# First attention of a decoder kernel: queries and keys projected turned, rotated and split on full tiles, and placed by DMAs

## The diff under test

The projection now has query and key dims on the partitions. Five units of 128 partitions by 512 columns take the place of the eight token tiles: one for the queries of each batch (two halves of eight heads by 256 tokens) and one, unit 1, for the keys of all batches. The half-head swap of the rotation is a ScalarE copy between partitions, the sums of squares are small matmuls, the scales are widened on GpSimd and turned back on TensorE. The pieces are full tiles, and 30 DMAs on SyncE's queue write each piece into the 16 rows of each slot that wants it. The stack transposes and the copies behind them are gone, as are 28 idle matmuls. The sums of absolute weights, the thresholds that come from them and the turning of Wo move from the front into the back. The late weight loads are issued after two of the four small DMAs of row maxima. The core of the diff:

```diff
+        Q_SLOTS = {"hi": (0, 1, 2), "mid": (3, 4), "lo": (5,)}
+        K_SLOTS = {"hi": (1, 3, 5), "mid": (2, 4), "lo": (0,)}
+        KEYS = 1
+        PIECE = {"hi": 0, "mid": 1, "lo": 2}
...
+        def restack0(eng, u, part):
+
+            eng.wait_ge(A[0][part], u + 1)
+            for slot in (K_SLOTS if u == KEYS else Q_SLOTS)[part]:
+                if u == KEYS:
+                    to = Kh0[slot:STK:PIECES].rearrange("p h b s -> p (h b s)")
+                else:
+                    to = Qh[slot:STK:PIECES, u - 1 if u else 0].rearrange("p h s -> p (h s)")
+                eng.dma_start(to, piece0(u, part)).then_inc(restacked0(u), 16)
...
             early_loads(sp)
+            for u, part in ((0, "hi"), (KEYS, "hi"), (0, "mid"), (0, "lo"), (KEYS, "mid"), (KEYS, "lo"), (2, "hi"), (2, "mid"),
+                            (2, "lo"), (3, "hi"), (3, "mid"), (3, "lo"), (4, "hi"), (4, "mid"), (4, "lo")):
+                restack0(sp, u, part)
+            mrow_dmas(sp, 0, 0)
+            mrow_dmas(sp, 0, 1)
             late_loads(sp)
-
-            for b in range(B):
-                mrow_dmas(sp, 0, b)
+            mrow_dmas(sp, 0, 2)
+            mrow_dmas(sp, 0, 3)
...
+            pool.wait_ge(w["ident"], LOADS["ident"])
+            pool.tensor_copy(rope_wide[:, :, :, :].rearrange("p a b (d h) -> p (a b) d h", h=8),
+                             rope[:, :, :, :].rearrange("p a b d -> p (a b) d").unsqueeze(3).to_broadcast([P, 4, HD, 8]))\
+                .then_inc(ones_set, 1)
+
...
+            def widen_scales(u):
+
+                pool.wait_ge(A[0]["scales"], 1 if u < 3 else 2)
+                for m in range(2):
+                    c0 = scale_columns(u) + 16 * m
+                    last = pool.tensor_copy(scales_wide[u][:, m].rearrange("p k (d h) -> p k d h", h=8),
+                                            qrs[:, c0:c0 + 16].rearrange("p (k h) -> p k h", k=2).unsqueeze(2)
+                                            .to_broadcast([P, 2, HD, 8]))
+                last.then_inc(A[0]["widened"], 1)
+
+            def low(u):
+
+                pool.wait_ge(A[0]["mid"], u + 1)
+                pool.tensor_tensor(piece0(u, "lo").rearrange("p (m s) -> p m s", m=2), left0[u],
+                                   piece0(u, "mid").rearrange("p (m s) -> p m s", m=2), ALU.subtract).then_inc(A[0]["lo"], 1)
+
+            for u in range(3):
+                widen_scales(u)
+            low(0)
+            low(KEYS)
+            widen_scales(3)
+            widen_scales(4)
+            for u in range(2, UNITS):
+                low(u)
...
+                def squares_and_swap(u):
+
+                    act.wait_ge(a["proj"], u + 1)
+                    nc.scalar.activation(squares[u], unit0(u), ACT.Square).then_inc(a["squared"], 1)
+                    if u >= 3:
+
+                        act.wait_ge(a["swap_read"], u - 2)
+                    copy(swapped_u[u % 3][0:64], unit0(u)[64:P])
+                    copy(swapped_u[u % 3][64:P], unit0(u)[0:64]).then_inc(a["swapped"], 1)
+
+                def values_out():
+
+                    act.wait_ge(a["v_proj"], 1)
+                    copy(V1[:, :, 0:KV0, 0:HD], bank(5).rearrange("p (t h d) -> p t h d", t=TT, d=HD)).then_inc(a["v_ready"], 1)
+
+                def high(u):
+
+                    act.wait_ge(a["scaled"], u + 1)
+                    copy(piece0(u, "hi").rearrange("p (m s) -> p m s", m=2), turned_u[u]).then_inc(a["hi"], 1)
+
+                def middle(u):
+
+                    act.wait_ge(a["rem"], u + 1)
+                    copy(piece0(u, "mid").rearrange("p (m s) -> p m s", m=2), left0[u]).then_inc(a["mid"], 1)
...
                 if L == 0:
-                    act.wait_ge(ones_set, 3)
-                    for tt in range(3):
-                        values_and_squares(tt)
-                    evac_xT(0, 2, 4)
-                    values_and_squares(3)
-
-                    abs_sums()
-                    values_and_squares(4)
-                    values_and_squares(5)
-                    hi_part(0)
-                    values_and_squares(6)
-                    values_and_squares(7)
-                    hi_part(1)
-                    mid_part(0)
-                    mid_part(1)
-                    evac_stacks(0)
-                    hi_part(2)
-                    hi_part(3)
-                    mid_part(2)
-                    mid_part(3)
-                    evac_groups(act, copy, NG0 - 1, NG0, "act")
-                    evac_stacks(2)
-                    evac_stacks(3)
+                    squares_and_swap(0)
+                    squares_and_swap(KEYS)
+                    squares_and_swap(2)
+                    act.wait_ge(ones_set, 4)
+                    values_out()
+                    squares_and_swap(3)
+                    high(0)
+                    high(KEYS)
+                    middle(0)
+                    high(2)
+                    middle(KEYS)
+                    squares_and_swap(4)
+                    middle(2)
+                    high(3)
+                    high(4)
+                    middle(3)
+                    middle(4)
                     return
...
+                        if L == 0 and step == 0 and g == 0:
+                            evac_groups(act, copy, NG0 - 1, NG0, "act")
+
+                            act.wait_ge(a["lo"], UNITS)
+                            abs_sums()
...
-            def root_mean_squares(b0):
+            def root_mean_squares(part):
 
                 a = A[0]
-
-                dve.wait_ge(a["squared"], 2 * b0 + 4)
-                sq = qsq.rearrange("p a t n -> p (a t n)")
-                v.tensor_reduce(qss[:, :], sq.rearrange("p (h d) -> p h d", d=HD), X, ALU.add).then_inc(a["summed"], 1)
-                dve.wait_ge(a["summed"], b0 // 2 + 1)
-                link(v.tensor_scalar(qss[:, :], qss[:, :], 1.0 / HD, RMS_EPS, ALU.mult, ALU.add))
-                rsqrt(qrs[:, :], qss[:, :], qnt[:, :])
-                rq = qrs[:, :].rearrange("p (t h) -> p t h", t=4)[:, :, 0:H]
-                link(v.tensor_tensor(rq, rq, gain[:, :].unsqueeze(1).to_broadcast([P, 4, H]), ALU.mult))
-
-            def normed_queries_and_keys(b):
-
-                n = 2 * HEADS0
-                scale = qrs[:, (b % 2) * n:(b % 2 + 1) * n]
-                q3 = rotated(b).rearrange("p t (h d) -> p (t h) d", d=HD)
-                v.tensor_tensor(q3, q3, scale.unsqueeze(2).to_broadcast([P, n, HD]), ALU.mult).then_inc(A[0]["sq"], 1)
-
-            def rotate(b):
+                lo, hi = ((0, 3 * UH), (3 * UH, UNITS * UH))[part]
+                dve.wait_ge(a["summed"], part + 1)
+                ss, rs, t_ = qss[:, lo:hi], qrs[:, lo:hi], qnt[:, lo:hi]
+                link(v.tensor_scalar(ss, bank(7, hi - lo, lo), 1.0 / HD, RMS_EPS, ALU.mult, ALU.add))
+                rsqrt(rs, ss, t_)
+                first = UH if part == 0 else lo
+                rq = qrs[:, first:hi].rearrange("p (u n) -> p u n", n=UH)
+                v.tensor_tensor(rq, rq, gain8[:, :].unsqueeze(1).to_broadcast([P, 2, UH]), ALU.mult).then_inc(a["scales"], 1)
+
+            def rotate(u):
 
                 a = A[0]
-                hf = HD // 2
-                for k in range(2):
-                    if b < 2:
-                        dve.wait_ge(a["proj"], 2 * b + k + 1)
-                    else:
-                        dve.wait_ge(a["squared"], 2 * b + k + 1)
-                    qi, ri, si = (z.rearrange("p (h d) -> p h d", d=HD)
-                                  for z in (projection(2 * b + k, D + 64), rotated(b)[:, k, :], turned_part[:, k, :]))
-                    cos = rope[:, k, 0, :].unsqueeze(1).to_broadcast([P, HEADS0, HD])
-                    s1 = rope[:, k, 1, 0:hf].unsqueeze(1).to_broadcast([P, HEADS0, hf])
-                    s2 = rope[:, k, 1, hf:HD].unsqueeze(1).to_broadcast([P, HEADS0, hf])
-                    v.tensor_tensor(ri, qi, cos, ALU.mult)
-                    v.tensor_tensor(si[:, :, 0:hf], qi[:, :, hf:HD], s1, ALU.mult)
-                    v.tensor_tensor(si[:, :, hf:HD], qi[:, :, 0:hf], s2, ALU.mult).then_inc(a["proj_read"], 1)
-                dve.wait_ge(a["proj_read"], 2 * b + 2)
-                ro = rotated(b)
-                link(v.tensor_tensor(ro, ro, turned_part, ALU.add))
+
+                def over_halves(table):
+                    return table.unsqueeze(1).to_broadcast([P, 2, S])
+
+                dve.wait_ge(a["swapped"], u + 1)
+                v.tensor_tensor(turned_u[u], unit0(u), over_halves(cosines), ALU.mult).then_inc(a["proj_read"], 1)
+                link(v.tensor_tensor(swapped_u[u % 3], swapped_u[u % 3], over_halves(sines), ALU.mult))
+                dve.wait_ge(a["proj_read"], u + 1)
+                v.tensor_tensor(turned_u[u], turned_u[u], swapped_u[u % 3], ALU.add).then_inc(a["swap_read"], 1)
+
+            def scaled(u):
+
+                a = A[0]
+                dve.wait_ge(a["swap_read"], u + 1)
+                dve.wait_ge(a["spread"], u + 1)
```

(215 more changed lines are left out.)

225 lines of the change are left out of this document (69 added, 156 removed).

## The computation

```python
q = (x @ Wq.T + bq)   # 4 batches, 256 tokens, 16 heads of 16
k = (x @ Wk.T + bk)   # 4 key heads of 16, each used by 4 query heads
v = (x @ Wv.T + bv)
q, k = rms_norm(q), rms_norm(k)          # over the 16 dims of a head
q, k = apply_rope(q), apply_rope(k)      # the dims d and d+8 of a head are turned by an angle of the token
q = q * q_gain                           # one gain a head
a = softmax(causal(q @ k.T * 16 ** -0.5))
out = (a @ v) @ Wo.T + bo
x = layernorm(x + out)
```

## The kernel as it stood

| what | value |
|---|---|
| median of 3 runs | 446.31 us (445.5 to 448.42) |
| profiled execution: span, the time that its page gives | 447.6 us, 7678 instructions |
| PE busy | 384.9 us (86%) |
| DVE busy | 324.9 us (73%) |
| ACT busy | 222.6 us (50%) |
| POOL busy | 106.9 us (24%) |
| 30 to 40 us: PE, DVE, ACT, POOL busy | 4.96, 9.24, 7.88, 0.00 us |
| 40 to 50 us | 6.19, 9.52, 8.13, 0.00 us |
| 50 to 60 us | 8.25, 7.67, 8.17, 0.00 us |
| 60 to 70 us | 7.30, 9.74, 0.38, 0.00 us |

### Its profile

How to read it: one execution, slowest core, us unless ns; L and a number is a source line. 1 busy time by engine, 2 the same in 40 slices (tenths; PEclk the granted TensorE clock), 3 DMA queues, 4 the chain that set the end, 5 groups by cost and what they waited for, 6 DMA issues and landing times.

```text
span 447.6 us, 7678 instructions
## 1 busy us (share of the span) xinstructions
PE 384.9 (86%) x2846; PEld 294.3 (66%) x2848; DVE 324.9 (73%) x849; ACT 222.6 (50%) x422; POOL 106.9 (24%) x132
## 2 busy tenths in 40 slices
PE   3967676999798766689999899999989999999993
PEld 1634454676585544458976566677777888888883
DVE  3499989778857988966754898689396754857545
ACT  1287822656553696766646255455453244422320
POOL 5410002736922145207237500001011000001001
PEclk9999899999988988679999999999997999999998
DMA  6920020000000000000008995560000000000101
GB/s 179 297 94 2 2 77 4 4 4 4 1 1 1 1 2 0 0 1 0 2 1 188 213 185 111 105 172 2 3 0 0 1 1 0 2 0 1 47 1 47
DMA packets 18551, 19.67 MB, mean 44 GB/s; under 512 B 2700, under 2 KB 17364, under 8 KB 18260
## 3 DMA queue, kind: packets, MB, share of 16 engines
q1 hardware_dynamic: 17652, 18.93, 17.0%
q10 hardware_dynamic: 864, 0.27, 0.3%
HBM read 11.56 MB, written 1.05 MB: 28 GB/s over the span
## 4 chain that ended last, share of the span: by engine, by line
PE 59%; DVE 26%; ACT 5%; DMA 5%; issue 3%; POOL 1%; SPq 0%; ACTq 0%; DVEq 0%; POOLq 0%
PE PS L2589 14%; PE PS L2605 7%; DVE mx L1495 4%; DMA arena<-in_L_ffn_w 4%; PE PS L2529 3%; PE PS L2513 3%; PE PS L2246 3%; PE PS L2287 3%; PE PS L403 2%; DVE mx L1490 2%; PE PS L2000 2%; PE PS L2214 2%; PE PS L2256 2%; PE PS L2067 2%; PE PS L2013 2%
## 5 line engine op out<-in xcount | busy, mean ns | idle before, releaser
L1028 ACT ACTIVATE PT<-PS 128x512 f32<-128x512 f32 x96 | 53.5, 594 | 32.3 <-PE PS L2214 32.2
L2589 PE MATMUL PS<-arena_r 128*128 128x512 f32 x264 | 67.2, 406 | 0.0
L2589 PEld LDWEIGHTS PS<-arena_r 128*128 128x128 f32 x264 | 50.3, 196 | 10.0
L758 POOL TENSOR_SCALAR va<-mv 128x4 f32<-128x4 f32 x11 | 5.5, 501 | 180.0 <-DVE mv L1295 180.0
L2605 PEld LDWEIGHTS PS<-arena_r 128*128 128x128 f32 x264 | 34.3, 191 | 1.7
L1875 DVE TENSOR_TENSOR V<-PS,xb 128x512 f32<-128x512 f32 x21 | 14.5, 692 | 28.6 <-PE PS L2589 28.0
L2605 PE MATMUL PS<-arena_r 128*128 128x256 f32 x264 | 34.9, 283 | 0.0
L1229 ACT ACTIVATE V<-PS 128x512 f32<-128x512 f32 x22 | 13.2, 599 | 43.0 <-PE PS L2589 43.0
L2151 PE MATMUL PS<-masks,ident 128*128 128x512 bf16 x72 | 27.5, 382 | 4.1 <-DVE mx L1495 2.6
L885 ACT ACTIVATE arena<-PS 96x1024 bf16<-96x1024 bf16 (+5 forms) x36 | 24.8, 720 | 11.0 <-PE PS L2467 4.3
L777 POOL TENSOR_SCALAR_AFFINE_SELECT PT<-PT 128x512 f32<-128x512 f32 x16 | 11.9, 744 | 68.1 <-ACT PT L1028 67.8
(11 more groups left out here) (255 smaller groups left out, 922.4 us busy)
## 6 DMA issues: line engine op xcount, KB each, us to landing
arena<-arena SPq DMA_DIRECT2D x24, 260.0 KB, 5.5
arena<-in_L_ffn_w SPq DMA_DIRECT2D x2, 1408.0 KB
arena<-in_L_ffn_w SPq DMA_DIRECT2D x2, 1024.0 KB, 11.7
arena<-in_L_ffn_w SPq DMA_DIRECT2D x2, 704.0 KB, 6.2
arena<-in_fside_BxS2xS SPq DMA_DIRECT2D x1, 1024.0 KB, 12.1
out<-x SPq DMA_DIRECT2D x4, 256.0 KB, 2.2
x<-in_x SPq DMA_DIRECT2D x1, 768.0 KB, 8.5
arena<-in_L_attn_Wq SPq DMA_DIRECT2D x2, 256.0 KB, 4.1
```

The source lines that it names most:

```text
L1028: nc.scalar.activation(PT[:, n % 2, 512 * j:512 * (j + 1)], bank(3 + j), ACT.Exp, scale=NEG_SCALE)\
L2589: last = mm(bank(2 * (n % 2) + gu), wp[c][:, gu, c_ * P:(c_ + 1) * P], xp[5][:, c, blk * 512:(blk + 1) * 512], start=(step == 0 and c == 0 ...
```

## On the chip

Run time went up by 0.56%.

| | before | after |
|---|---|---|
| median of 20 runs each | 446.84 us (444.87 to 452.26) | 449.97 us (446.49 to 451.98) |
| ratio after to before, 95% interval | | 1.0056 (1.0040 to 1.0072) |
| profiled execution: time; span | span 447.6 us | 446.49 us; span 444.8 us |
| first row maximum begins | 60.12 us | 62.84 us |
| output of the first attention is divided for the last time | 136.75 us | 139.90 us |

The kernel is slower by half a per cent, although VectorE and ScalarE have 12 and 10 us less to do. The profiled execution of after is the quickest of its twenty, and the two traces differ by some microseconds behind 140 us, where nothing was changed, so the two spans are not compared.

The account below looks back on a forecast made before the run. The prediction took VectorE's work in the front as the bound: 446.3 us, less 10 for an earlier first row maximum, plus 2 given back in the back, made 438 us. It predicted 438.0, between 433.0 and 444.0.

Parts of the forecast that it names:

- what counts is how long VectorE needs for the new front: Front, up to the first row maximum: VectorE's work sets its length, so VectorE reaches the maxima near 50 us, 10 earlier.
- VectorE's waits: Front: waits for the third unit's squares, and twice for GpSimd's widening and TensorE's turning, together 5 to 7 us.
- The half clock: Back: a slower TensorE clock after a nearly idle front, one of three causes together costing over 10 us; no separate size.
- VectorE's sum: Front: 25 wide operations, 18.5 us, and two chains of short ones, about 3 us each; 24 to 25 us from near 19.
- The DMAs: Front: they do not hold it; the first twelve carry half of 260 KB and should have landed by 45 us.
- The return in the back: Back: absolute sums wait for the last low part, and VectorE takes thresholds between maxima; 1.5 to 2.5 us given back.
- The rest only shifted: Rest of the kernel: it should only shift, with no term of its own in the sum.
- the other side: Back: absolute sums, queued row-maximum DMAs and slower TensorE clock cost over 10 us, giving 449; slower by over 1%: 0.09.

## Afterwards

### Why the prediction was wrong

It was wrong on the time and on the sign: 438.0 us were forecast, 446.84 became 449.97.

- **The step that failed** is "what counts is how long VectorE needs for the new front", and in the sum its term for VectorE's waits: 5 to 7 us were forecast, 18.6 measured. The prediction took the engine that had been busiest before as the limit after. TensorE, whose products, sums and transposes the change rewrote, stood in it only with the first unit's projection, the wait for the squares and the turning of the scales, and its queue of projections and sums had no term. The main cause of the outcome is that queue: it is served in order, and the third batch's queries stood behind 7.6 us of value products (24.15 to 31.7 us) and 5.2 us of sums of squares and ended at 41.3 us, so VectorE, which rotates them next, was busy for 5.2 of the 16 us from 26 to 42 us. The first row maximum, with which the part behind the front begins, came at 62.84 us, not at 50; before the change it came at 60.12. With the values moved behind the second sums and nothing else changed the kernel took 442.34 us and the maximum came at 55.68. With the values in two halves, the sums in bf16 and all queries projected, squared and rotated ahead of the scales, it took 438.0 us, the maximum came at 51.02 and VectorE's waits were 4.7 us.
- **The half clock** was named, but for the back and without a term. It came in the front: TensorE's granted clock went to 0.50 while it was busy all the time with products of 64 and 8 columns, and the 14.2 us from 27.0 to 41.3 ran mostly at it. At the rows of the upper clock (0.72 us for a value tile with its bias, 2.85 for the 12 sums where the values stood late, 2.54 for a batch's queries) the same work would take 8.3 us, so that by estimate some 6 us of the queue are the half clock's. With 14 wide products put between, the clock stayed at 1.00 to 38 us, the maximum came 2.0 us earlier in spite of the 4.0 us that these products take, and the kernel took 445.87 us. So the half clock made the queue longer; how the loss divides between it and the order is not shown, but moving the values alone won 7.2 us with the clock as low as before. The change had also taken 28 idle products of the same width out of the front; whether those held the clock was not tried. By "TensorE: Matmul & The Clock Gate" of the Trainium skill (Part 1, "What's actually happening") the half rate is the idle state and activity releases it. The trace agrees where TensorE waited (in the run with the wide products the clock fell behind 38 us, busy 2.06 of 4 us), and differs in the front, where the clock read 0.50 at 4.00 of 4.00 us busy; what was measured decides.
- **VectorE's sum held.** 24 to 25 us were forecast; the 25 wide operations and the two chains of short ones took 17.7 + 6.1 = 23.8 us, and the start near 19 us was at 19.32. One operation was left out: the copy of a mask right ahead of the first maximum, 1.19 us, where it had taken 0.20 before the change.
- **The DMAs held nothing**, as forecast: the 30 DMAs that place the pieces land in 2.5 us each, and TensorE took up the first scores without a gap behind its last scales. The DMAs of the row maxima did not queue behind them either, as the last of the 30 was issued by 68.3 us and the first of those, which waited for ScalarE, at 71.5.
- **The return in the back** was forecast as 1.5 to 2.5 us. The thresholds took 0.88 between the maxima, and the absolute sums held nobody: with them taken early, the kernel took 450.8 us. From the first maximum to the last division it was 77.06 us, and 76.63 before.
- **The rest only shifted**, as forecast: the last division of the first attention came 3.15 us later, beside 3.13 us between the medians. In the eight kernels run here the median less the moment of that division is 306.9 to 310.8 us. It is argued from marks and medians, as the two traces differ by some 6 us behind the division.
- **Two numbers came near by luck.** The prediction named 449 us for the other side, by a loss of over 10 us in the back; it came in the front, and the back lost 0.43. And the 438.0 us of the reordered kernel are the forecast to the digit, but its last division came only 5.6 us earlier than before the change; the rest of its gain lies behind, where nothing was changed, and no run tells why.

### What to carry to other kernels

When a change moves work between engines, add up the queue of every engine in program order, and ask at which place in it stands what the next engine waits for; the engine that was the limit before may not be it after. Work that is needed late, such as the values here, belongs in the gaps of an in-order queue, behind what others wait for. Narrow products are dear twice over: each brings a weight load of its own, and here the clock fell under a row of them.

### What the hardware showed that was not expected

- The granted clock fell to its lower level under full busy time. In the changed kernel TensorE was busy for 4.00 of 4.00 us in each window from 26 to 38 us, with products of 64 and then 8 columns, and the clock read 0.63, 0.50 and 0.50; it read 1.00 again in the window from 42 us, after a stretch of products of 256 columns. With one 128x512 bf16 product in front of each value tile and of each half of the early sums it read 1.00 up to 38 us. No run here tells what in the narrow products lowers it.
- Weight loads were busy for 3.64 and 3.82 of 4 us in that stretch. "Perfetto Trace Analysis" of the Trainium skill ("Identifying the Most-Contended Engine") says that the busy time of matmuls is a poor measure of how near TensorE is to its peak, and sends the reader to the arithmetic done and to the weight loads. The trace agrees: at 4.00 of 4.00 us busy TensorE was at sums that took 5.22 us in fp32 and 0.41 in bf16.
- 12 fp32 products of 8 columns took 5.22 us at the half clock and 2.85 at the full one, and 12 in bf16 0.41 us on the chain at the half clock: 435, 238 and 34 ns each. In fp32 each brought two weight loads of 302 ns on average, in bf16 one of 103.
- The mask copy of 128x192 bf16 on VectorE took 0.20 us before the change, with GpSimd idle, and 1.19 after it. In the changed kernel, in the one with the values late and in the one with all queries first, a GpSimd operation began 0.03 or 0.04 us ahead of it, and the copy ended within 0.1 us of the end of that operation. No run keeps the two apart, so the cause is not shown.
- A DMA that takes 128 KB from 128 partitions into 16 rows landed in 2.5 us (median of 30), and the twelve of them that the first scores wait for delayed nothing in the changed kernel: they began at 59.23 us, without a gap behind the last scales.
